# Layer 0: the transpose and copy of the normed x, the second dt projection and the exponential in other half slots

### What is the reference?

```python
xn = _layernorm(x)
# state space block, on rmsnorm(xn) * rms_w
xi, z = split(rmsnorm(xn) @ in_proj)
xi = silu(conv(xi) + conv_b)
dt, Bm, Cm = split(xi @ x_proj)
delta = softplus(dt @ dt_w + dt_b)
h = exp(delta * A) * h + (delta * xi) * B      # scan over 256 tokens
y = (sum_s h * C + xi * D) * silu(z)
# mixture of experts: 8 experts, all computed, gated
probs = softmax(xn @ Wr + br)                  # logits, then top-p gate
ffn = sum_e gate_e * (relu(xn @ W1_e + b1_e) @ W2_e + b2_e)
x = x + (xn + y @ out_proj) + ffn
```

### What was edited?

In the tables, TensorE's transposes of the normed x (xnt) go from half slot 17 to -1 (the last of the pass before), and ScalarE's copy of them to xnT (xn) from 18 to -1. The second dt projection (dt1) and its two passes (d1) go from 16 to 15, and the exponential of the softplus (exp) from 17 to 16. The transposes become the second thing that a pass writes to FRO, so the counts of `front` and `xT_copied` that others wait for are renumbered: the first x projection now waits for both copies, the logits wait for the passes on the dt projections, and GpSimd's next write to XN waits for the second count of `front` instead of the seventh.

```diff
--- before.py
+++ after.py
@@ -200,8 +200,8 @@
     START_AT = 27
     HS = 2 * SLOTS
     EARLY = 7
-    PE_AT = dict(xqt=-2, x0=0, x1=4, out=8, xproj=10, dt0=12, dt1=16, xnt=17, logits=19, z0=23, z1=27, gt=29)
-    ACT_AT = dict(xr=-2, tap0=2, tap1=4, tanh=6, dtb=10, d0=14, d1=16, xn=18, exp=17, one=17, ln=18, gexp=20, tz0=23, tz1=27, gt=29)
+    PE_AT = dict(xqt=-2, xnt=-1, x0=0, x1=4, out=8, xproj=10, dt0=12, dt1=15, logits=19, z0=23, z1=27, gt=29)
+    ACT_AT = dict(xr=-2, xn=-1, tap0=2, tap1=4, tanh=6, dtb=10, d0=14, d1=15, exp=16, one=17, ln=18, gexp=20, tz0=23, tz1=27, gt=29)
     DVE_AT = dict(conv0=3, conv1=5, xi=8, soft=19, lg=19, lnw=20, gate1=23, z0=25, gate2=27, z1=29, ev1=3, store=9, stat=12, ev0=21)
     POOL_AT = dict(xm=-7, xq=-4, xs=-4, ff=10, r=20, dx=23, rank=23, yz1=3, yz0=22, delta=20, lg=21, keep=27)
     GATE_AT = 3
@@ -475,7 +475,7 @@
                 last.then_inc(front.sem, 1)
             if h == PE_AT["x0"]:
 
-                pe.wait_ge(xT_copied.sem, xT_copied.at(n, 1))
+                pe.wait_ge(xT_copied.sem, xT_copied.at(n, 2))
                 nc.tensor.matmul(FRO[:], inproj[:, 0:P], xrT[:], start=True, stop=True).then_inc(front.sem, 1)
             if h == PE_AT["x1"]:
 
@@ -503,13 +503,13 @@
             if h == PE_AT["xnt"]:
 
                 pe.wait_ge(xn_ready.sem, xn_ready.at(n, 3))
-                pe.wait_ge(u_done.sem, u_done.at(n, 2))
+                pe.wait_ge(xT_copied.sem, xT_copied.at(n, 1))
                 for j in range(J0):
                     last = nc.tensor.transpose(FRO[:, j * P:(j + 1) * P], XN[:, j, :], ident[:])
                 last.then_inc(front.sem, 1)
             if h == PE_AT["logits"]:
 
-                pe.wait_ge(xT_copied.sem, xT_copied.at(n, 2))
+                pe.wait_ge(u_done.sem, u_done.at(n, 2))
                 for j in range(J0):
                     last = nc.tensor.matmul(FRO[:, j * E0:(j + 1) * E0], xnT[:, q, j * P:(j + 1) * P], Wr[:], start=True, stop=True)
                 last.then_inc(front.sem, 1)
@@ -639,7 +639,7 @@
 
         def delta_input(k, n):
 
-            act.wait_ge(front.sem, front.at(n, 5 + k))
+            act.wait_ge(front.sem, front.at(n, 6 + k))
             nc.scalar.activation(umax[:, k, :], bank(n, k)[:], ACT.Relu, bias=dtb[:, k:k + 1])
             nc.scalar.activation(soft[:, k, :], bank(n, k)[:], ACT.Abs, bias=dtb[:, k:k + 1]).then_inc(u_done.sem, 1)
 
@@ -653,7 +653,7 @@
 
                     if k == 0:
                         act.wait_ge(z_done.sem, z_done.at(n - 1, 2))
-                    act.wait_ge(front.sem, front.at(n, 2 + k))
+                    act.wait_ge(front.sem, front.at(n, 3 + k))
                     nc.scalar.activation(xch[:, k, :], bank(n, k)[:], ACT.Identity, scale=convw[:, k, 3:4], bias=convb[:, k:k + 1]).then_inc(tap_done.sem, 1)
             if h == ACT_AT["tanh"]:
 
@@ -662,7 +662,7 @@
                 nc.scalar.activation(th[:], xch[:], ACT.Tanh).then_inc(tanh_x.sem, 1)
             if h == ACT_AT["dtb"]:
 
-                act.wait_ge(front.sem, front.at(n, 4))
+                act.wait_ge(front.sem, front.at(n, 5))
                 act.wait_ge(b_stored.sem, b_stored.at(n - 1, 16))
                 nc.scalar.copy(dtB[0:DT_AT + RANK, :], FRO[0:DT_AT + RANK, :]).then_inc(dt_copied.sem, 1)
             if h == ACT_AT["d0"]:
@@ -676,7 +676,7 @@
             if h == ACT_AT["xn"]:
 
                 act.wait_ge(upf.sem, upf.at(n - 2, E0 * FB))
-                act.wait_ge(front.sem, front.at(n, 7))
+                act.wait_ge(front.sem, front.at(n, 2))
                 nc.scalar.copy(xnT[:, q, :], FRO[:]).then_inc(xT_copied.sem, 1)
             if h == ACT_AT["exp"]:
 
@@ -775,7 +775,7 @@
                 if isinstance(n, int) and n == 2:
                     pool.wait_ge(stat_step2, 21)
 
-                pool.wait_ge(front.sem, front.at(n - 1, 7))
+                pool.wait_ge(front.sem, front.at(n - 1, 2))
                 pool.wait_ge(xi_loaded.sem, xi_loaded.at(n, 16))
 
                 pool.sem_inc(paced, 1)
```

### What did one profiled run look like?

How to read it: one execution, slowest core, us unless ns; L and a number is a source line. 1 busy time by engine, 2 the same in 40 slices (tenths; PEclk the granted TensorE clock), 3 DMA queues, 4 the chain that set the end, 5 groups by cost and what they waited for, 6 DMA issues and landing times. The chain is left out here.

```text
span 2167.2 us, 41765 instructions
## 1 busy us (share of the span) xinstructions
PE 1941.7 (90%) x14386; PEld 1129.5 (52%) x14386; DVE 1681.5 (78%) x2731; ACT 1340.8 (62%) x2423; POOL 1310.3 (60%) x1005
## 2 busy tenths in 40 slices
PE   5789999999999999999999999957999999988775
PEld 3455555555555555555555555534555555554442
DVE  5689888888798888887988888857888877774345
ACT  3677676776776777767767777631555555544343
POOL 2586886877867778778687787744433333325430
PEclk7999999999999999999999999976999999998787
DMA  8632633515425335154153362316444444454438
GB/s 205 145 93 56 137 81 80 136 36 124 105 47 134 84 75 138 39 120 112 43 137 84 70 136 66 82 45 174 120 115 123 116 114 116 118 155 129 119 95 239
DMA packets 212029, 235.27 MB, mean 109 GB/s; under 512 B 31590, under 2 KB 150414, under 8 KB 207694
## 3 DMA queue, kind: packets, MB, share of 16 engines
q1 hardware_dynamic: 207116, 227.98, 42.2%
q0 software_dynamic: 2048, 4.18, 0.7%
q10 hardware_dynamic: 2640, 0.24, 0.1%
HBM read 165.51 MB, written 66.85 MB: 107 GB/s over the span
## 5 line engine op out<-in xcount | busy, mean ns | idle before, releaser
L733 POOL TENSOR_TENSOR dBx<-REP,BC 128x1024 f32<-128x1024 f32 x256 | 604.2, 2362 | 260.1 <-DVE dA L906 227.7
L906 DVE TENSOR_TENSOR_SCAN dA<-dA,dBx 128x512 f32<-128x512 f32 x512 | 626.5, 1224 | 151.9 <-POOL dBx L733 105.8
L405 PE MATMUL UP<-xnT,W 128*128 128x512 f32 x1024 | 524.3, 631 | 56.7 <-ACT hT L607 43.4
L414 PEld LDWEIGHTS DN<-W,hT 128*128 128x128 f32 x4096 | 469.3, 192 | 99.4 <-issue 88.2
L414 PE MATMUL DN<-W,hT 128*128 128x128 f32 x4096 | 495.7, 278 | 0.3 <-ACT GD L614 0.3
L598 ACT ACTIVATE dA<-REP,A 128x512 f32<-128x512 f32 x512 | 354.2, 695 | 86.9 <-DVE PR L915 78.7
L607 ACT ACTIVATE hT<-UP,b 128x512 f32<-128x512 f32 x512 | 355.5, 694 | 78.6 <-PE UP L405 70.7
L915 DVE TENSOR_TENSOR PR<-dA,BC 128x512 f32<-128x512 f32 x512 | 353.6, 691 | 33.7 <-DVE dA L906 21.0
L405 PEld LDWEIGHTS UP<-xnT,W 128*128 128x128 f32 x1024 | 180.3, 195 | 296.6 <-issue 150.5
L1810 DVE TENSOR_REDUCE NM<-S 128x4 f32<-128x1024 f32 (+1 forms) x192 | 234.1, 1219 | 128.1 <-PE S L1355 76.8
L1569 ACT ACTIVATE PT<-S 128x1024 f32<-128x1024 f32 x192 | 197.1, 1026 | 124.5 <-PE S L1355 94.5
(11 more groups left out here) (251 smaller groups left out, 2667.1 us busy)
## 6 DMA issues: line engine op xcount, KB each, us to landing
BC<-s_b SPq DMA_DIRECT2D x128, 256.0 KB, 6.2
REP<-s_dx SPq DMA_DIRECT2D x124, 256.0 KB, 7.5
REP<-s_delta SPq DMA_DIRECT2D x124, 256.0 KB, 8.8
s_parts<-SPL SPq DMA_DIRECT2D x64, 192.0 KB
KS<-s_parts SPq DMA_DIRECT2D x64, 192.0 KB
QS<-s_parts SPq DMA_DIRECT2D x64, 192.0 KB
s_dx<-tz SPq DMA_DIRECT2D x16, 512.0 KB, 3.1
s_y<-zeros SPq DMA_DIRECT2D x32, 256.0 KB, 2.9
```

The source lines that it names most:

```text
L405: nc.tensor.matmul(UP[k % 2][:], W1[:, e % E0, f * P:(f + 1) * P], xnT[:, q, :], start=True, stop=True).then_inc(upf.sem, 1)
L414: last = nc.tensor.matmul(DN[:, j * P:(j + 1) * P], hT[:, e % 2, f, j * P:(j + 1) * P], W2[:, e, f, :], start=(f == 0), stop=(f == FB - 1))
L733: nc.gpsimd.tensor_tensor(dBx[:, s % 2], DX[:, h, j:j + 2, :], BC[:, q // 2, q % 2, :].unsqueeze(1).to_broadcast([P, 2, T0]), ALU.mult).th ...
L906: nc.vector.tensor_tensor_scan(h, h, dBx[:, k // 2 % 2, k % 2, :], 0.0, ALU.mult, ALU.add).then_inc(scan_done.sem, 1)
```

### How fast was the old version?

| what | value |
|---|---|
| median of 3 executions | 2127.51 us (2127.39 to 2127.61) |
| span of the profiled execution | 2167.2 us |
| mean granted TensorE clock | 0.943 |
| 600 to 1300 us (layer 0): busy PE / DVE / ACT / POOL | 668.56 / 595.30 / 504.07 / 533.60 us of 700 |
| 641 to 728 us (one pass, 87 us): busy PE | 81.83 us, granted clock 0.96 |

### Faster or slower?

The edit cost 0.52% of the run time.

The kernel with the change took 2136.91 us (median of 4 executions, 2133.59 to 2143.35) against 2127.45 us before (also 4 executions): a ratio of 1.0052, 95% interval 1.0035 to 1.0069. It is slower by 0.5%, about 9.5 us. The profiled execution after has a span of 2131.8 us, shorter than the 2167.2 us of the one before, so the two spans say nothing of the change; the passes of layer 0 inside them are compared instead. The last copy to xrT (L650) starts at 1276.2 us before and at 1282.8 us after.

The account below looks back on a forecast made before the run. TensorE, VectorE and GpSimd pass the limit to and fro, with ScalarE gapless after half slot 15. Terms 0.9 + 0.5 less about 0.4 give 1.0 us a pass, 15 us in 15 passes: 2142 us, range 2110 to 2153.

Parts of the forecast that it names:

- the largest term of the sum: Logits, th and GpSimd's pass 0.9 us late in a layer 0 pass, because the exponential delays the down projection.
- The exponential ahead of the Relu passes of half slot 17 holds the down projection, 0.9 us.: Second hT pass of half slot 17 moves from 898.08 to about 899.2 us; down projection starts about 899.9, not 899.04.
- The transposes, taken out there, shorten nothing.: Moving the transposes (about 0.5 us) to half slot 31 no longer shortens anything before TensorE's down projection.
- 0.5 us of transposes in half slot 31, where TensorE is full.: At the end of a pass, the moved transposes add about 0.5 us to TensorE's work.
- VectorE and GpSimd have no slack up to the z pass, so the lag reaches TensorE.: TensorE waits on the z pass in 5 of 8 passes, so most lag reaches it; about 0.4 us off for slack.
- The release 0.6 us sooner and the spared slow clock: Rival: stop at 908.00 shrinks from 2.62 to about 1 us, clock stays up; 1.7 us a pass, 2102 us; faster 0.25.
- a part of the lead would be kept back: Caveat to the faster way: the late GpSimd chain would keep back part of its 25 us gain; no size given.

### Why was the prediction right in direction and too large in size?

The prediction was 2142 us, slower, in a range of 2110 to 2153 us, with a chance of 0.62 for slower; measured were 2136.91 us, 9.5 us more than before instead of 15; a traced pass became 0.5 us longer, not 1.0.

The main cause of the measured loss: the second dt projection's two ScalarE passes (1.2 us together) now stand ahead of the Relu passes of half slot 16, on a ScalarE that works without a gap there. The up projections that wait for those Relu passes run 0.5 us longer (4.32 us for four, against 1.88 and 1.98), and logits, th, and GpSimd's dx follow late. With this half of the change alone the kernel was 0.37% slower (interval 0.23 to 0.52%), 14 traced passes took 5.3 us more, and logits, th and dx were 0.6 us late. With the other half alone, the normed x, it was 0.11% slower (-0.06 to 0.27%), not to be told from no change, and the 14 passes took 1.6 us more: those across the loop's branch 1.0 us each, while five others took 0.6 us less each. With the dt passes late as well, that saving is gone and the cost at the branch stays. Both together measured 0.52%, and 7.3 us in the 14 passes. That the direction came true is in part luck: the largest term of the sum had a wrong cause, and the cost at the branch was not in it.

- *The exponential ahead of the Relu passes of half slot 17 holds the down projection, 0.9 us.* This step failed. The up projections of half slots 16 and 17 are those of the next expert; the down projections of 18 and 19 need Relu passes that were made in half slots 12 and 13. With the exponential put back to half slot 17 and the rest of the change kept, the logits stood at the same 20.61 us. (Such offsets count from the pass's transfer of B to memory, the store of B.) What holds TensorE is the dt passes ahead of the first two Relu passes.
- *The transposes, taken out there, shorten nothing.* Failed too: with the normed x alone moved, the logits came 0.40 us sooner. So the lag of the full change at the logits is 0.22 us (0.61 less 0.40), and 0.26 at th and dx, where the sum had 0.9. This is the term that was mis-sized.
- *0.5 us of transposes in half slot 31, where TensorE is full.* The size was about right: TensorE came 0.23 us late to the transposes, and 0.66 us late to the first x projection behind them. But in passes that do not cross the loop's branch the whole change cost next to nothing (85.25 against 85.18 us). Across the branch, TensorE reached it 0.67 us later and stood behind it 2.53 instead of 1.84 us, and the pass took 1.04 us more. With the normed x alone, and both sets of transposes one half slot sooner still, so that a down projection stood last before the branch again, the stop was back at 1.93 us; TensorE came 0.52 us later to the branch instead, and the kernel was 0.16% slower (0.03 to 0.29%). Nothing in the prediction looked at the branch.
- *VectorE and GpSimd have no slack up to the z pass, so the lag reaches TensorE.* Right, for the lag that there was: the z pass came 0.23 us late, and TensorE's work behind it 0.22 us. That TensorE's wait for the z pass grew from 1.3 us in 5 passes to 7.1 us in 8 is for the larger part not this lag but TensorE's lead, told next.
- *The release 0.6 us sooner and the spared slow clock*, the way to a faster kernel: both happened, and gave nothing. The stop went from 2.6 to 1.74 us, and in most passes the granted clock stayed at 2.4 GHz behind it (in 660 us of layer 0 its mean rose from 0.97 to 0.99). Measured from the store of B, TensorE's next down projection started at 28.4 us instead of 30.3. Of this lead of 1.9 us most was given back in a stop of 1.48 us at 45.8 us, in which TensorE waited for ScalarE's Relu pass and which the kernel before did not have, and the rest in waiting for the z pass. ScalarE had itself stood 4.65 us for a product of VectorE, whose scan had waited 4.68 us for GpSimd's dBx: this chain came 0.2 us later than before, whatever TensorE had gained. The kernel with the change shows by itself that the slow clock was worth nothing here: in the three passes (of the last 13 of the 14) in which the clock did fall behind the stop of 1.74 us, the stop of 1.48 us was gone, and the work behind the z pass started at 50.1 us, as in the others. That a part of the lead would be kept back was said; all of it was.

The five traced passes between crossings of the branch fit the later of two marks, within 0.3 us in the mean of each kernel: the start of dx plus 52.4 us, or that of the first x projection plus 28.57 us. The two figures were read from the same traces, so the fit is a description and no proof. Cutting 0.5 us of GpSimd work ahead of dx (half of the columns of y times z0) brought the changed kernel to a ratio of 1.0011, cutting about as much behind dx only to 1.0039, though the x projection came equally early in both; the intervals of these two ratios just overlap (0.9997 to 1.0025, 1.0022 to 1.0056), but the passes that do not cross the branch took 84.75 against 85.18 us. That dx acts through its store and the loads behind it is the likely path; no run isolated those transfers. The 14 traced passes show 7.3 of the measured 9.5 us. The traced execution was the fastest of the four after (2133.59 us, 6.1 us above the median before), and these four spread over 10 us. In the traces of the seven kernels other than the one before, what lies outside the 14 passes took between 914.5 and 923.4 us, so the rest of the program moves by as much as the effect; what moves it is open.

### What carries over to other kernels?

Before calling a pass late, follow the index of its wait: work of the same half slot often belongs to another stage and has slack of several half slots. When one engine gains and the kernel doesn't, look for every handover on which its lead is given back (here ScalarE's Relu pass, behind VectorE's and GpSimd's scan chain, and then the z pass), and try a cut of that chain ahead of the store that starts the next pass's loads as well as behind it. When a wait gets shorter in one pass, look at the clock in that pass before crediting the edit. In a loop, look at passes that cross the branch by themselves: they have their own limit, and what stands last before the branch counts there.

### What did the runs show of the hardware?

The stop of TensorE behind the loop's branch depended on what it did last before it. With 16 matmuls of 128 x 128 of the down projection last it was 1.45 to 2.22 us in 15 crossings of three kernels (before; dt projection alone moved; both sets of transposes one half slot sooner). With four transposes last (0.60 us) it was 2.16 to 2.68 us in 25 crossings of five kernels. The traces show a difference that fits. At each crossing the queue that the profile's page lists as "q8 instruction" moves 16 KB in one transfer of 0.88 to 1.50 us, and TensorE goes on 1.52 to 1.86 us after its end. With the down projection last the transfer started 1.00 to 1.13 us before TensorE's last work ended, in 15 of 15 crossings; with the transposes last only 0.42 to 0.53 us before, in 23 of 25. So 0.6 us less of the transfer lay behind work, which is about what the stop grew by. The Trainium skill, page "Runtime: NRT & Kernel Launch", section "Instruction fetch mechanics", says that a taken branch whose target is outside the two pages held forces a fetch before execution can go on; the traces agree, with the transfer at each crossing and the stop of 1.45 to 2.68 us that ends behind it. That the transfer starts earlier because longer instructions are still queued is likely; no run here isolated it.

The granted clock fell to the 1.2 GHz level behind a TensorE stop of 2.6 us in the middle of a pass (0.50 from 910 us on). Before the change it did so in 13 of the 14 passes traced, all but the first. Behind the stop of 1.74 us in the same place after the change it fell in 3 of these 13 and stayed at 2.4 GHz in the others, but with the GpSimd pass behind dx cut short it fell in 10 of 13 behind a stop of 1.75 us. So the length of this stop alone does not decide it, and what else does is open.
